# A Mixture-of-Experts stage regrouped: gelu and the residual part over 1024 columns at a time

## The edit

The unit of stage A becomes one chunk of two batches of the same expert: 64 such units per stage. PE makes the up products of both batches into two neighbouring banks (0 and 1, or 2 and 3, in turn); ACT takes each gelu once over 2 x 512 columns, and DVE the low part once over 1024. The down products of a unit follow two units later instead of one item (four chunks) later. The gating of a finished pair of items stands behind the third chunk of the next pair, the router's steps ahead of the low parts of units 1 to 5, and `pe_gates` behind down(1). The matmuls, their sizes and their number stay, as do the gates' DMAs and POOL's additions. Helpers named in the diff and left alone: `products` makes the three matmuls, `dve_gate` gates one item, `next(router)` issues the router's next few DVE instructions.

```diff
--- before.py
+++ after.py
@@ -18,6 +18,7 @@
 F = 512
 FC = F // P
 EXPERTS0, EXPERTS1 = 8, 4
+UNITS0 = EXPERTS0 * NB // 2 * FC
 LAYERS = 8
 HEADS, DH = 16, 8
 PAIRS = HEADS // 2
@@ -123,6 +124,8 @@
         hid32 = view(0, FC, SEQ)
         hid_hi = [over(f"hid_hi{i}", "arena", 9856 + 2048 * i, [FC, SEQ]) for i in range(2)]
         hid_lo = [over(f"hid_lo{i}", "arena", at, [FC, SEQ]) for i, at in enumerate((2048, 6144))]
+        hid2_hi = over("hid2_hi", "arena", 9856, [FC, 2, SEQ])
+        pair_lo = [over(f"pair_lo{i}", "arena", at, [2, 2, SEQ]) for i, at in enumerate((2048, 6144))]
         x_hi, x_lo = over("x_hi", "res", 0, [NB, SEQ]), over("x_lo", "arena", 13952, [NB, SEQ])
         w_hi = [sb("w_hi0", [P, SLOT_COLS], F32R), over("w_hi1", "sq", 0, [SLOT_COLS])]
         w_lo = [over(f"w_lo{s}", "wslot", s * SLOT_COLS, [SLOT_COLS]) for s in range(2)]
@@ -207,7 +210,7 @@
                 count["g"] += EXPERTS0
                 count["parts"] += A_PIECES * EXPERTS0
                 count["added"] += NB * EXPERTS0
-                count["up"] += NB * EXPERTS0
+                count["up"] += UNITS0
             elif kind == "B":
                 count["ln"] += 1
                 count["w"] += LAYERS
@@ -590,38 +593,61 @@
             if e == 0:
                 pe.wait_ge(S["x_parts"], 4 * c["moe_call"] + t + 1)
 
+        def pair_low(k):
+            return pair_lo[k // 2][:, k % 2]
+
         def pe_experts0(pe, c):
-            items = NB * EXPERTS0
-
-            def up(item, k):
-                s, t = item // NB % 2, item % NB
+
+            def up(u):
+                n, k = u // FC, u % FC
+                s = n // 2 % 2
                 if k == 0:
-                    pe_parts(pe, c, item, A_PIECES)
-                if item:
-                    pe.wait_ge(S["hi_ok"], 4 * (c["added"] + item - 1) + k + 1)
-                products(pe, k, A_W1 + k * P, s, x_hi[:, t, :], x_lo[:, t, :], True, True).then_inc(S["up_mm"], 1)
-
-            for item in range(items + 1):
-                for k in range(FC):
-                    if item < items:
-                        up(item, k)
-                    if item:
-                        pe_down(pe, c, item - 1, k, A_W2, 4)
-                if item == 1:
+                    pe_parts(pe, c, 2 * n, A_PIECES)
+                    pe_parts(pe, c, 2 * n + 1, A_PIECES)
+                if u >= 2:
+                    pe.wait_ge(S["hi_ok"], 4 * c["added"] + 2 * (u - 1))
+                for i in range(2):
+                    t = 2 * (n % 2) + i
+                    mm = products(pe, 2 * (u % 2) + i, A_W1 + k * P, s, x_hi[:, t, :], x_lo[:, t, :], True, True)
+                mm.then_inc(S["up_mm"], 1)
+
+            def down(u):
+                n, k = u // FC, u % FC
+                s = n // 2 % 2
+                pe.wait_ge(S["hid_ok"], 4 * c["added"] + 2 * (u + 1))
+                for i in range(2):
+                    item = 2 * n + i
+                    if k == 0:
+                        if item >= 4:
+                            pe.wait_ge(S["gated_ok"], c["added"] + item - 3)
+                        if 4 + item == LOGIT_BANK:
+                            pe.wait_ge(S["lg_read"], c["moe_call"] + 1)
+                        if 4 + item == GATE_BANK:
+                            pe.wait_ge(S["gate_cp"], c["moe_call"] + 1)
+                    mm = products(pe, 4 + item % 4, A_W2 + k * P, s, hid2_hi[:, k, i, :], pair_low(k)[:, i, :],
+                                  k == 0, k == FC - 1)
+                    if k == FC - 1:
+                        mm.then_inc(S["down_mm"], 1)
+
+            for u in range(UNITS0 + 2):
+                if u < UNITS0:
+                    up(u)
+                if u >= 2:
+                    down(u - 2)
+                if u == 3:
                     pe_gates(pe, c["moe_call"], EXPERTS0)
 
         def act_experts0(act, c):
-            for item in range(NB * EXPERTS0):
-                s = item // NB % 2
-                n = 4 * (c["added"] + item)
-                for k in range(FC):
-
-                    act.wait_ge(S["up_mm"], 4 * (c["up"] + item) + k + 1)
-                    bias = wslot[:, s, A_B1 + k:A_B1 + k + 1]
-                    act.activation(hid_hi[item % 2][:, k, :], ps[:, k, :], ACT.Gelu, bias=bias)
-                    if item:
-                        act.wait_ge(S["hid_ok"], n - 4 + k + 1)
-                    act.activation(hid32[:, k, :], ps[:, k, :], ACT.Gelu, bias=bias).then_inc(S["hi_ok"], 1)
+            for u in range(UNITS0):
+                n, k = u // FC, u % FC
+                s = n // 2 % 2
+                act.wait_ge(S["up_mm"], c["up"] + u + 1)
+                bias = wslot[:, s, A_B1 + k:A_B1 + k + 1]
+                two = ps[:, 2 * (u % 2):2 * (u % 2) + 2, :]
+                act.activation(hid2_hi[:, k], two, ACT.Gelu, bias=bias)
+                if u >= 2:
+                    act.wait_ge(S["hid_ok"], 4 * c["added"] + 2 * (u - 1))
+                act.activation(hid32[:, 2 * (u % 2):2 * (u % 2) + 2, :], two, ACT.Gelu, bias=bias).then_inc(S["hi_ok"], 2)
 
         def dve_gate(dve, c, item, bias, banks):
             e, t = item // NB, item % NB
@@ -680,24 +706,26 @@
 
         GATE_LAG0, GATE_LAG1 = 2, 1
 
+        def dve_pair_low(dve, c, u):
+            k = u % FC
+            dve.wait_ge(S["hi_ok"], 4 * c["added"] + 2 * (u + 1))
+            dve.tensor_tensor(pair_low(k), hid32[:, 2 * (u % 2):2 * (u % 2) + 2, :], hid2_hi[:, k].bitcast(F32),
+                              ALU.subtract).then_inc(S["hid_ok"], 2)
+
         def dve_experts0(dve, c, router):
-            items = NB * EXPERTS0
             next(router)
-            for item in range(items + GATE_LAG0):
-                e, t = item // NB, item % NB
-                if item < items:
-                    for k in range(FC):
-                        if (item, k) in ((0, 1), (0, 2), (0, 3), (1, 1), (2, 1)):
-                            next(router, None)
-                        dve_low(dve, 4 * (c["added"] + item) + k + 1, item, k)
-                        if t == 2 and k >= FC - A_PIECES and e + 1 < EXPERTS0:
-                            dve_weights(dve, c, A_PIECES, e + 1, k - FC + A_PIECES)
-                if item == GATE_LAG0 + 2:
-                    dve_gate(dve, c, item - GATE_LAG0 - 1, True, 4)
-                if item == GATE_LAG0 + 1:
-                    dve_gate(dve, c, 0, True, 4)
-                elif item > GATE_LAG0:
-                    dve_gate(dve, c, item - GATE_LAG0, True, 4)
+            for u in range(UNITS0):
+                e, pair, k = u // (2 * FC), u // FC % 2, u % FC
+                if 1 <= u <= 5:
+                    next(router, None)
+                dve_pair_low(dve, c, u)
+                if pair and 1 <= k <= A_PIECES and e + 1 < EXPERTS0:
+                    dve_weights(dve, c, A_PIECES, e + 1, k - 1)
+                if k == 2 and u > FC:
+                    for i in range(2):
+                        dve_gate(dve, c, 2 * (u // FC - 1) + i, True, 4)
+            for i in range(2):
+                dve_gate(dve, c, NB * EXPERTS0 - 2 + i, True, 4)
 
         def dve_mean_out(dve, n, t, bank):
             dve.wait_ge(S["ln_mean"], 4 * n + t + 1)
```

## The computation

```python
def _L0_ffn_ref(x, gate_w, w1, b1, w2, b2):
    ...
    logits = xt @ gate_w.T
    probs = jax.nn.softmax(logits, axis=-1)
    top_w, top_i = jax.lax.top_k(probs, TOP_K)
    top_w = top_w / (top_w.sum(axis=-1, keepdims=True) + 1e-09)
    h = jnp.einsum('td,ndh->tnh', xt, w1) + b1
    h = jax.nn.gelu(h, approximate=False)
    out_all = jnp.einsum('tnh,nhd->tnd', h, w2) + b2
    sel = jnp.take_along_axis(out_all, top_i[:, :, None], axis=1)
    out = (sel * top_w[:, :, None]).sum(axis=1)
...
x = x + 0.5 * _L0_ffn_ref(_layernorm(x, axis=-1), ...)      # A
x = x + _L0_attn_ref(_layernorm(x, axis=-1), ...)           # B, 8 layers
x = x + 0.5 * _L0_ffn_ref(_layernorm(x, axis=-1), ...)      # A
x = x + 0.5 * _L1_ffn_ref(_layernorm(x, axis=-1), ...)      # C
x = x + _L1_attn_ref(_layernorm(x, axis=-1), ...)           # D
x = x + 0.5 * _L1_ffn_ref(_layernorm(x, axis=-1), ...)      # C
```

## Where the time went without the edit

| | us |
|---|---|
| kernel before, median of 3 runs | 1993.16 (1983.94 to 1996.46) |
| the profiled execution, its own time | 1990.68 |
| its span in the trace | 1989.0 |
| PE busy | 1755.5 (88%) |
| DVE busy | 1498.4 (75%) |
| ACT busy | 1313.0 (66%) |
| POOL busy | 635.2 (32%) |
| mean granted TensorE clock | 0.946 of full speed |

### One profiled run, no edit

One profiled execution on the slowest core, in us unless ns is written; L12 is line 12 of the kernel. 1 busy time (PEld: TensorE's weight loads), 2 busy tenths in 40 slices (PEclk: granted clock), 3 DMA queues, 4 the chain that ended last, 5 costly groups with the idle time before them and its releaser, 6 DMA issues. The chain is left out here.

```text
span 1989.0 us, 24861 instructions
## 1 busy us (share of the span) xinstructions
PE 1755.5 (88%) x8863; PEld 1113.6 (56%) x8883; DVE 1498.4 (75%) x2457; ACT 1313.0 (66%) x2105; POOL 635.2 (32%) x761
## 2 busy tenths in 40 slices
PE   8999899889888989999778887999786877888998
PEld 5888566656665656887333332787232333333786
DVE  6888787877787767887877773787788777773787
ACT  6999677677767677998445666555653445666554
POOL 1444311111101112444424423132688425423131
PEclk8999999999999988999888999999889889998999
DMA  3221000000000001221000000110456000000210
GB/s 97 85 69 64 22 19 1 19 19 19 15 5 19 11 11 58 79 68 48 17 1 1 1 1 1 60 58 1 122 152 178 4 1 1 1 1 1 73 45 21
DMA packets 35082, 73.14 MB, mean 37 GB/s; under 512 B 3600, under 2 KB 8080, under 8 KB 34960
## 3 DMA queue, kind: packets, MB, share of 16 engines
q1 hardware_dynamic: 34960, 71.56, 11.4%
HBM read 70.03 MB, written 1.51 MB: 36 GB/s over the span
## 5 line engine op out<-in xcount | busy, mean ns | idle before, releaser
L678 DVE TENSOR_TENSOR hid_lo<-arena,hid_hi 128x512 fp32r<-128x512 f32 x384 | 342.2, 904 | 67.8 <-ACT arena L624 65.8
L1810 DVE TENSOR_REDUCE arena<-ps 128x1 f32<-128x512 f32 (+3 forms) x352 | 215.4, 640 | 59.0 <-PE ps L1429 54.4
L1601 ACT ACTIVATE arena<-ps 128x1024 f32<-128x1024 f32 (+3 forms) x256 | 168.2, 703 | 109.5 <-PE ps L1444 108.9
L562 PE MATMUL ps<-x_hi,w_hi 128*128 128x512 f32 x512 | 209.2, 409 | 1.7 <-DVE arena L793 1.7
L563 PE MATMUL ps<-x_lo,w_hi 128*128 128x512 f32 x512 | 203.7, 398 | 0.0
L564 PE MATMUL ps<-x_hi,w_lo 128*128 128x512 f32 x512 | 203.6, 398 | 0.0
L621 ACT ACTIVATE hid_hi<-ps,wslot 128x512 fp32r<-128x512 f32 x256 | 177.1, 692 | 32.6 <-PE ps L564 4.6
L1716 POOL TENSOR_SCALAR_AFFINE_SELECT arena<-arena 128x256 f32<-128x256 f32 x256 | 110.5, 437 | 233.5 <-ACT arena L1601 230.5
L624 ACT ACTIVATE arena<-ps,wslot 128x512 f32<-128x512 f32 x256 | 175.1, 684 | 0.0
L1425 PE MATMUL ps<-arena 128*128 128x128 bf16 (+3 forms) x496 | 126.0, 315 | 40.0 <-DVE arena L1810 16.2
L645 POOL TENSOR_TENSOR x<-x,arena 128x512 f32<-128x512 f32 x64 | 108.3, 1696 | 146.7 <-DVE arena L636 146.7
(11 more groups left out here) (330 smaller groups left out, 4208.7 us busy)
## 6 DMA issues: line engine op xcount, KB each, us to landing
arena<-gates_dram SPq DMA_DIRECT2D x96, 256.0 KB, 3.5
arena<-bc_dram SPq DMA_DIRECT2D x79, 256.0 KB, 3.4
wslot<-pack_a SPq DMA_DIRECT2D x16, 514.5 KB, 3.5
wslot<-pack_b SPq DMA_DIRECT2D x8, 900.5 KB, 4.5
wslot<-pack_c SPq DMA_DIRECT2D x8, 768.0 KB, 4.2
res<-x_in SPq DMA_DIRECT2D x4, 256.0 KB, 5.0
out_dram<-res SPq DMA_DIRECT2D x4, 256.0 KB, 2.9
con<-consts_dram SPq DMA_DIRECT2D x1, 575.0 KB, 4.0
```

Source lines behind the costliest of these rows:

```text
L562: pe.matmul(ps[:, bank, :], w1, hi, start=start, stop=False)
L678: dve.tensor_tensor(hid_lo[item % 2][:, k, :], hid32[:, k, :], hid_hi[item % 2][:, k, :].bitcast(F32), ALU.subtract).then_inc(S["hid_ok"], 1)
L1601: act.activation(pt[:, u % NPT, :, 0:n], ps[:, 2 * r:2 * r + 2, 0:n], ACT.Exp, scale=SCALE).then_inc(S["exp_ok"], 1)
L1810: dve.tensor_reduce(neg_max[:, i, heads[0]:heads[-1] + 1:step], ps[:, bank, 0:len(heads) * keys].rearrange("p (m k) -> p m k", k=keys), AX ...
```

## On the chip

Change in run time: +1.5%.

| | before | after |
|---|---|---|
| median of 6 runs | 1989.63 us (1982.56 to 1996.46) | 2019.16 us (2012.29 to 2026.03) |
| span of the profiled execution | 1989.0 us | 2010.6 us |
| ratio after to before | | 1.015, 95% interval 1.0132 to 1.0168 |

The change makes the kernel 1.5% slower, 29.5 us by the medians. The profiled execution of after was the fastest of its six. To compare traces I use the length of each A stage, from PE's first up product to the first matmul of the layer norm that follows it.

The account below looks back on a forecast made before the run. The prediction took PE as the only bound in the body of both A stages, unchanged in time. About 3 us at each stage's start and 2.5 us at its end made 5.5 us, 11 us for two: 2004 us, range 1990 to 2014 us.

Parts of the forecast that it names:

- PE alone is the bound in the body of the stages: Body of both A stages: PE busy 50.00 of 50 us, ACT and DVE with idle time, so the body takes the same time.
- the wide gelus shorten ACT's work, off the path: Stage body, ACT: a pair of wide gelus takes some 2.2 us of the 2.76 us PE needs for 12 matmuls.
- the transpose of the gates comes 3 us later, at 41.2 us: Stage start: router's last step stands behind unit 3's low part, moving PE's transpose from 38.11 to about 41.2 us.
- PE ends 2.2 us later at the end of a stage: Stage end: last gelu, low part and down products end PE some 2.2 us later; with gates and additions about 2.5 us.
- the best hope: Matmuls of both stages: 0.015 us less for each of 1536, 23 us in all, would make about 1981 us.

## Looking back

### Why the prediction was wrong

The main cause of the slowdown of 1.5% (29.5 us) is the late hand-over of weights between experts, which the prediction did not look at: 14 times PE started 1.22 us late, 17 us in all. The diff keeps the matmuls but moves two things that PE needs: DVE's rounding copies of the next expert's weights, with POOL's subtraction behind them, and the router's last step. With the weight copies alone put one unit earlier, the two stages that the diff touches took 17.9 us less (398.61 to 380.75 us). With the transpose of the gates alone put two units later they took 14.8 us less. With both, the kernel took 1986.35 us, ratio 0.9991 to the kernel before, with the wide gelus in place; the two stages took 365.50 us, before 364.13. The first cost is the larger by the stage lengths; the whole-kernel medians of the two (2005.62 and 2003.18 us) lie within their scatter and do not rank them.

- The prediction said that PE alone is the bound in the body of the stages, and so that the body takes the same time. The first half held for the kernel before, 50.00 us busy of 50. The second is the step that failed. A bound engine with no idle time shows how much work it has, but not how little its suppliers have to spare. In the kernel before, the weights' low part had been ready 0.87 to 1.38 us before PE used it at the seven changes of expert of the first stage, 1.35 us at the one followed here. The new unit is 2.78 us long, and the copies stand behind the low parts of units 5 and 6 of an expert's units 0 to 7; POOL then ended at 126.28 us and PE, free at 125.11, started at 126.33. That is 1.22 us, 14 times, 17 us. The prediction worked out the start and the end of a stage, but none of the seven changes of expert between them, although the placing of the copies is a line of the diff.
- It said that the wide gelus shorten ACT's work, off the path. Right. One wide gelu took 1.107 us where two narrow ones took 1.37. With both edits, at nearly the old pace of PE, ACT was busy for 38.2 us of 50 where it had been 45.7, and this bought nothing.
- It said that the transpose of the gates comes 3 us later, at 41.2 us. Right as a time: it came at 41.31 us, and counted from the first up product it came 3.1 and 3.6 us later than before, 6.7 us for both stages where 6 were forecast. What the term left out is that PE's clock fell while PE stood idle for 5.2 and 5.5 us ahead of it. Nine matmuls then took 3.80 us instead of 2.1 in the first stage and fifteen took 6.24 us instead of 3.5 in the second, 4.5 us more.
- It said that PE ends 2.2 us later at the end of a stage, and that the additions make it 2.5. Too large (its own terms, 2.2 + 1.2 + 1.4 - 2.8, give 2.0). After the last up product 18 matmuls of down products are left, not 12, so more of the last gelu and low part is hidden. PE waited 1.09 us there, some 1.25 us with the restart, 2.5 us for both stages where 5 were forecast.
- It named as the best hope that PE's own pace improves. The pace fell by 0.7%: matmuls without a wait between them started 0.2305 us apart before and 0.2321 us after, with both edits too, 2.5 us over both stages. (The 0.228 us of the prediction divides 50 us by a count that takes in matmuls cut by the window's edges.) What slows it is open.

The sum for both stages is then 17 + 6.7 + 4.5 + 2.5 + 2.5 = about 33 us of the 34.5 us measured. The rest, over 1 us, was not assigned. The direction was right. The size was not: 11 us were forecast and 29.5 came, and most of what was missing is the hand-over of weights.

### What to carry to other kernels

When a pipeline's unit grows, go through everything that is placed by unit index (copies, splits, router steps, DMA triggers), not only the loop's own operations. For each one, compare in the trace when it is ready with when it is used: in the pair followed here 1.35 us of slack became a delay of 1.22 us, a shift of 2.57 us, nearly one new unit of 2.78. By this one case, slack of less than one new unit is at risk, even where the bound engine shows no wait at all. And price a long idle stretch of TensorE with the slow matmuls that may follow it, not with the wait alone.

### What the runs showed of the hardware

- The clock fell behind long holes in PE's work and not behind short ones, but the length of a hole alone did not decide it. Holes of 1.04 to 1.08 us, seven a stage, left the granted clock at 1.00 in every window of the body. With the weight copies put late in the old kernel the holes were 2.9 us long: behind 11 of 14 the clock fell (a window behind one shows 0.66), behind three it stayed at 1.00. After holes of 5.2 and 5.5 us it was 0.50, 1.2 GHz, for 3.8 and 6.2 us. The Trainium skill, in "TensorE: Matmul & The Clock Gate", section "What's actually happening", says that the slow clock is the default state and that activity releases it; the trace agrees, since the matmuls returned to 0.23 us each while PE was kept busy.
- DVE and POOL hindered each other where both work in SBUF. In the old kernel with late weight copies, a subtraction of 512 columns on DVE, 0.69 us alone, took 1.55 us when it began 0.28 us into one of POOL's. POOL's next one took 1.65 us instead of 1.28 when it began 0.16 us into one of DVE's. The Trainium skill, in "SBUF — State Buffer", section "SBUF: two separate sides", describes a port pair that the two share as an exclusive lock, which a DVE operation with two SBUF inputs takes too. Both cases come near to it: waiting for the other engine's rest of 1.00 and 0.52 us and then taking the time alone would make 1.69 and 1.80 us, each about 0.15 us more than measured.
